# An audio tower on one core: TensorE's products on constants left out

### Which function is being tuned?

```python
xc = concatenate([x[:, i:i + 746, :] for i in range(5)], -1)
h = relu(xc @ W.T + b)                            # then normalised over batch and time
h = gamma * (h - mean) * rsqrt(var + eps) + beta
n = layernorm(h)                                  # single-head attention, 128 wide
h = h + softmax((n @ Wq + bq) / sqrt(128) @ (n @ Wk + bk).T) @ n
n = layernorm(h)                                  # top-16 attention, 8 heads of 16
n = n + depthwise_conv3(n) + pos_b
q, k, v = split(n @ qkv_w.T + qkv_b)
idx = top_k(q @ k.T * scale, 16)                  # per row and head
out = h + (softmax over those 16) @ v[idx] @ wo_w.T + wo_b
```

### Which lines change?

The six tables of counts are empty, so `warm` issues nothing. Its wait for the copy of the last job goes with its products. Every other instruction, wait and place stays.

```diff
-WARM_MID = {4: 1, 12: 2, 16: 2, 20: 2, 24: 2, 28: 2, 42: 2}
-WARM_ROWS = {0: 3, 4: 5, 8: 1, 32: 3, 36: 3, 40: 4, 44: 3}
-WARM_END = {4: 1, 8: 1, 12: 1, 16: 1, 20: 1, 24: 1, 42: 1}
-ALONE_MID = {4: 2, 6: 2, 8: 2, 10: 2, 12: 2, 14: 2, 16: 2, 18: 2, 20: 2, 22: 2, 24: 2, 26: 2, 28: 2, 30: 2, 32: 2, 34: 2, 36: 2, 38: 2, 40: 2, 42: 2}
-ALONE_ROWS = {4: 3, 8: 3, 12: 3, 16: 3, 20: 3, 24: 3, 28: 3, 32: 3, 36: 3, 40: 3, 44: 3}
-ALONE_END = {4: 3, 8: 3, 12: 3, 16: 3, 20: 3, 24: 3, 28: 3, 32: 1, 36: 1, 40: 3}
+WARM_MID = {}
+WARM_ROWS = {}
+WARM_END = {}
+ALONE_MID = {}
+ALONE_ROWS = {}
+ALONE_END = {}
```

### What did one profiled run look like?

How to read it: one execution, slowest core, us unless ns; L and a number is a source line. 1 busy time by engine, 2 the same in 40 slices (tenths; PEclk the granted TensorE clock), 3 DMA queues, 4 the chain that set the end, 5 groups by cost and what they waited for, 6 DMA issues and landing times. The chain is left out here.

```text
span 1310.0 us, 34922 instructions
## 1 busy us (share of the span) xinstructions
PE 1132.9 (86%) x13233; PEld 845.0 (65%) x13233; DVE 1112.0 (85%) x1854; ACT 979.9 (75%) x1677; POOL 337.1 (26%) x742
## 2 busy tenths in 40 slices
PE   5956589989999899989999899989998999988885
PEld 4635367766676667766677677766676667666664
DVE  1112199999999999999999999999999999999993
ACT  2126288887889788878888888878888888766674
POOL 1022512242124312251214312431225122311001
PEclk9979699999999999999999999999999999989998
DMA  2100100010001100011001000110001100100000
GB/s 74 47 0 1 55 10 20 20 56 19 14 18 56 32 20 20 20 47 31 20 20 56 28 15 20 49 39 20 18 17 52 32 20 20 56 27 20 18 18 25
DMA packets 36764, 37.52 MB, mean 29 GB/s; under 512 B 5048, under 2 KB 36472, under 8 KB 36600
## 3 DMA queue, kind: packets, MB, share of 16 engines
q1 hardware_dynamic: 36600, 35.31, 8.8%
HBM read 22.80 MB, written 12.49 MB: 27 GB/s over the span
## 5 line engine op out<-in xcount | busy, mean ns | idle before, releaser
L609 PE MATMUL pair<-stack 98*128 98x128 bf16 (+1 forms) x3072 | 472.4, 247 | 69.1 <-ACT wT L920 46.1
L609 PEld LDWEIGHTS pair<-stack 98*128 98x128 bf16 (+1 forms) x3072 | 276.6, 98 | 256.4 <-issue 130.3
L929 ACT ACTIVATE pen<-pair,top_b 128x746 bf16<-128x746 f32 x384 | 339.6, 884 | 96.6 <-DVE top_b L1070 91.7
L1057 DVE MAX8 top_a<-pair 128x8 f32<-128x746 f32 x384 | 357.7, 932 | 34.3 <-PE pair L609 33.7
L920 ACT ACTIVATE wT<-pair 128x768 f32<-128x768 f32 x384 | 311.5, 811 | 78.5 <-PE pair L609 78.3
L1070 DVE MAX8 top_b<-rest 128x8 f32<-128x746 f32 x384 | 356.5, 928 | 10.2 <-issue 0.7
L1063 DVE MATCH_REPLACE8 rest<-top_a,pair 128x746 f32<-128x746 f32 x384 | 355.0, 925 | 0.3 <-issue 0.3
L609 PE MATMUL pair<-neg_big,pen 128*128 128x128 bf16 x2304 | 310.6, 220 | 0.0
L609 PEld LDWEIGHTS pair<-neg_big,pen 128*128 128x128 bf16 x2304 | 226.3, 98 | 5.3 <-issue 0.2
L582 POOL CAST shift<-top_a 128x2 bf16<-128x2 f32 x192 | 37.2, 194 | 682.1 <-DVE top_a L1057 523.6
L609 PE MATMUL pair<-wT,v_aug 128*32 128x128 f32 x4608 | 148.7, 278 | 0.9 <-ACT wT L920 0.9
(11 more groups left out here) (116 smaller groups left out, 1217.2 us busy)
## 6 DMA issues: line engine op xcount, KB each, us to landing
qk_parts<-parts SPq DMA_DIRECT2D x48, 192.0 KB, 2.0
stack<-qk_parts SPq DMA_DIRECT2D x128, 72.0 KB
stack<-qk_parts SPq DMA_DIRECT2D x128, 48.0 KB
stack<-qk_parts SPq DMA_DIRECT2D x128, 24.0 KB
x_sb<-in_x_dram SPq DMA_DIRECT2D x8, 375.0 KB
out_dram<-res SPq DMA_DIRECT2D x8, 320.0 KB
out_dram<-res SPq DMA_DIRECT2D x8, 53.0 KB
W_rows<-in_L_tok_W_dram SPq DMA_DIRECT2D x1, 320.0 KB, 3.3
```

The costliest lines, as they stand in the source:

```text
L609: return nc.tensor.matmul(o, lhsT=l, rhs=r, start=start, stop=stop, skip_group_check=True)
L929: nc.scalar.activation(halves(pen[:, s, 0:N]), pair[s][:, :, 0:H2], ACT.Relu, bias=top_b[:, s, 7:8], scale=-1.0).then_inc(s_pen, 1)
L1057: apart(nc.vector.max(top_a[:, s, :], pair[s][:, :, 0:H2])).then_inc(s_ta, 1)
```

### What were the times without the change?

| what | us |
|---|---|
| time before, median of 3 runs | 1311.89 (1311.22 to 1312.39) |
| profiled execution, its own time | 1311.79 |
| span of the profiled execution | 1310.0 |
| DVE busy | 1112.0 (85%) |
| PE busy | 1132.9 (86%) |
| ACT busy | 979.9 (75%) |
| POOL busy | 337.1 (26%) |
| mean granted PE clock | 0.975 of full speed |

### What happened to the run time?

| | before | with the products left out |
|---|---|---|
| median of 4 runs, us | 1311.56 (1309.73 to 1312.39) | 1332.95 (1331.63 to 1334.51) |
| profiled execution, own time / span, us | 1311.79 / 1310.0 | 1331.83 / 1330.1 |
| mean granted PE clock | 0.975 | 0.939 |

What follows compares the result with a forecast made beforehand. The prediction took VectorE (DVE) to set the pace, busy 144.44 of 150 us from 540 to 690 us. Its terms summed as 1311.9 + 11 + 14 - 5 = 1332 us, with a range of 1309 to 1364 us.

Steps and rivals of the forecast that it cites:

- That DVE sets the pace, and that the loss would come through the clock: From 540 to 690 us VectorE is busy 144.44 of 150 us; without the products PE's clock falls more often.
- Five or six more falls in the last batch at 1.9 us each, 11 us: Last batch: gaps left open in every period bring five or six more clock falls, adding 11 us.
- One fall in each of seven batches at 2 us or more, 14 us: Seven earlier batches, periods with few jobs: one clock fall each at about 2 us or somewhat more, adding 14 us.
- A gain of 5 us from scores that come earlier: In-order PE with less work issues some score products earlier; 5 us credited of about 20 us of VectorE's waits.
- The way to the other side: PE's own work keeps the clock at 1.00, falls stay at one or two: about 1307 us; chance of faster 0.11.

### Why was the prediction right, and which of its terms were not?

**The main cause** is the clock of PE. With the products on constants left out, the gaps in which PE waits for other engines stand open, the granted clock falls to its lower level (1.2 GHz) behind them, PE's own work takes up to twice as long until the clock is back (the head's output 2.79 us in place of 1.52 us), and DVE, which sets the pace, waits for its scores. The time went from 1311.56 to 1332.95 us, and DVE's waits for PE inside the pipeline from 20.2 to 39.6 us. Eight products a batch put back, five of them in the one gap of 1.70 us behind which the clock falls in batches 1 to 5, took the loss of these batches from 0.7 to 0.85 us each to between -0.10 and 0.00 us (1327.94 us in all); fifteen put back where the clock stays up without them took away nothing (1332.12 us); the waits without the products, 1335.94 us against 1312.87 us for the kernel before on that chip, nothing either.

**That DVE sets the pace, and that the loss would come through the clock**: right. DVE's busy time is the same within 3 us, and the losses sit where the clock is low.

**Five or six more falls in the last batch at 1.9 us each, 11 us**: the sum was right (11.4 us), its factors were not. There were nine more falls, ten against one, at 1.3 us on average (11.4 / 9). By the clock in 2 us windows two of the ten lasted about 3.4 us, and by the starts of the steps they cost 0.35 us each; the other seven added ones lasted about 7 us and cost 0.8 to 2.1 us. With products put back in this batch and the four periods ahead of it alone, it lost 0.17 us.

**One fall in each of seven batches at 2 us or more, 14 us**: over-sized. Batches 1 to 5 had one fall each, as forecast, but at 0.69 to 0.85 us, and batch 6 lost 1.28 us. The argument was that a fall costs more where PE has more other work. But the clock was back after 3.4 us (it was 0.64 on average from 464 to 466 us in batch 2 and 0.50 from 466 to 468 us), with PE busy 1.70 and 2.00 of 2 us behind the fall, against about 7 us in most falls of the last batch, where PE was busy 1.34 and 1.64 of 2 us behind the one at 1181 us; two MAX8 waited 0.36 and 0.37 us. That the fuller PE is the reason is argued, not tried. Batch 0 made up much of the difference: it lost 5.9 us, as the clock was low at its start until about 168 us, against 162 us before, and then fell three times against once. The seven came to 11.0 us.

**A gain of 5 us from scores that come earlier**: this step failed. The reasoning took DVE's 20 us of waits for PE as open to less PE work. With 34 of a batch's 42 products gone, and no fall that cost anything, five batches together gained 0.14 us. About 13 of the 20.2 us of DVE's waits stand at the seams between batches (the last step of one or the first of the next), and leaving the products out did not shorten these. One wait did come from them. In batch 6 two products stand behind a wait of PE for ACT and ahead of the scores of step 41. This is the kernel before, PE's timeline and then DVE's:

```profile
1132.25 0.71 PE L609 MATMUL pair<-W_cols,wo_cols 128*128 128x128 f32 x4 [0.86 <-ACT v_rows L903]
1132.80 0.54 PE L609 MATMUL pair<-stack 96*128 96x373 bf16 x3
```

```profile
1133.38 0.94 DVE L1057 MAX8 top_a<-pair 128x8 f32<-128x746 f32 x1 [1.28 <-PE pair L609]
```

In the kernel after the same MAX8 does not wait:

```profile
1141.25 0.93 DVE L1057 MAX8 top_a<-pair 128x8 f32<-128x746 f32 x1
```

It starts 1.95 us behind the MAX8 that opens step 40, in place of 3.32 us; with the wait for the copy kept and only the products out it is 2.78 us, so of the 1.4 us gained 0.8 us belong to that wait. Then the clock falls, at 1144 us, and the gain is lost by step 44. So this part of the credit was real, 1.4 us in place of 5 us, and did not last.

The over-sized 14 us and this credit of 5 us nearly cancelled: 11.4 + 11.0 - 1.5 = 20.9 us measured in the profiled executions, against 11 + 14 - 5 = 20 us forecast. The 1.5 us are an earlier start of the pipeline in the profiled execution of the change; in the four experiments it started between 0.7 us earlier and 1.9 us later, so they differ from run to run. That the forecast of 1332 us came within 1 us of the 1332.95 us measured is in good part luck: its mechanism and its 11 us for the last batch held, and its other two terms missed in opposite directions.

**The way to the other side**, that PE's own work holds the clock, is true of most of a batch (steps 8 to 40 of batches 1 to 5) and fails at one gap of 1.70 us in each, at three places of batch 0, at two of batch 6 and in the whole last batch.

### What carries over to other kernels?

Products without a use are worth their place only in the gaps behind which the clock falls: find these in narrow windows (here PE busy 0.60 of 2 us, and a clock of 0.50 behind it), fill those, and look whether the rest does anything; here eight of 42 did the work in batches 1 to 5, though not in batch 0, which lost 2.4 us with them, nor in batch 6, which lost 0.8 us. Before crediting a gain to work that leaves an engine, check that this work stood between the waiting engine and what it waits for; a total of waits doesn't say so. And look for the place where filling work stands ahead of what the slowest engine waits for: here two products and the wait ahead of them held up one MAX8 by 1.3 us. To leave out these two alone was not tried. Compare the start of the same step in both traces: a table of shifts tells in which steps a loss arises, and where nothing changed.

### What did the runs show of the hardware?

The clock fell although PE was never idle for long: ahead of the fall at 1181 us its single waits were 1.21 and 0.86 us, with short products between them. It also fell at places where the same instructions had not brought a fall in another run: batch 0 lost 5.9 us in the change and 2.07 us in the kernel that differs from it only in the last batch and the four periods ahead of it, and the last batch, with the same instructions, lost 11.4 us in two kernels and 12.6 us in a third. A fall is not the same price everywhere: nothing in the last steps of a batch, where DVE waits anyway, 0.7 to 0.85 us at steps 4 to 8 of batches 1 to 5, and up to 2.1 us in the last batch, where the head's output (2.79 us in place of 1.52 us) falls into it.
